# Written-out loop programs with fixed PSUM banks, and another placement of the image and key passes

### Which function is being tuned?

```python
# x (8, 56, 128), ctx (8, 1500, 96); two gates per layer
x  = x + tanh(g_xattn[0]) * cross_attention(x, ctx)        # 16 heads of 8, softmax over 1500
h  = layernorm(x)
# token attention (4 heads, one shared key/value of 32), then a router and 8 experts + 1 shared, top 2
h  = h + softmax(q(rms(h)) @ kc(rms(h)).T) @ vc(rms(h)) @ Wo.T
x  = x + tanh(g_ffn[0]) * (h + shared(rms(h)) + sum_e combine[e] * expert_e(rms(h)))
# layer 1: ternary weights, inputs rounded to integers by the largest |value| of the whole tensor
vis = bitnet(ctx, W_d2v); img = bitnet(vis, W_img)         # (8, 1500, 128) each
fused = bitnet(layernorm(x), W_txt)
for Wa in (W_att0, W_att1):
    kv = bitnet(img, Wa); k = cat(kv, kv)
    fused = fused + 0.1 * softmax(fused @ k.T / sqrt(128)) @ k
x  = x + tanh(g_xattn[1]) * bitnet(relu(bitnet(cat(fused, mean(img)), W_f1)), W_f2)
x  = x + tanh(g_ffn[1]) * spiking_ffn(layernorm(x))        # 5 steps, W_fc and W_proj
```

### Which lines change?

The ring of three banks and its tables give way to written-out programs. Pieces alternate between two banks, values, shifts and most features use the third; each wait is written at its place. The features of entry 4 move from block 6 to block 7, and their eviction from VectorE to ScalarE; the ternary weights of layer 1 are spread over slots 8 to 11 of block 6. All 8 image passes stand at the point "x1", the maximum over the images at "ln", the key passes at "rms1" to expert 0; the natural-layout keys of the first five passes use one bank instead of two.

```diff
-        RING, STB, PVB = 3, 3, 7
+        R0, R1, R2, STB, PVB = 0, 1, 2, 3, 7
...
-        VIS = {4: [0], 5: [1], 6: [2, 3, 4], 7: [5, 6, 7]}
-        SHARED, OWN = [0, 1, 2, 3, 5], [4, 6, 7]
+        VALUES, KEYS, TURN = (0, 1, 2, 6), (3, 4, 5), 7
+        LATE = ((10, 11), (12, 13), (14, 15), (16,), (17,), (18,), (19, 20))
...
+        OWN = 6
...
+        def piece_bank(i):
+
+            return R1 if i == 20 or (i < 16 and i % 2) else R0
+
+        def keys_bank(c):
+
+            return R1 if c == 1 else R2
+
+        def features_at(b, t):
+
+            if b in (4, 5) and t in (8, 9, 10):
+                return [(b - 4, t - 8)]
+            if b == 6 and t in KEYS:
+                return [(2, KEYS.index(t))]
+            if b == 6 and t in (8, 9, 10):
+                return [(3, t - 8)]
+            return [(4 + t // NC, t % NC)] if b == 7 else []
...
         IMG = B
-        BESIDE = {"x1": [0], "ln": [1], "rms1": [2], "q": [3], "s": [4], "pt": [5, 6], "o": [7], "out": [8],
-                  "rms2": [9], "logits": [10, 11], "gate": [12], 0: [13], 1: [14], 2: [15], 3: [16], 4: [17]}
+        BESIDE = {"x1": [0, 1, 2, 3, 4, 5, 6, 7], "ln": [8], "rms1": [9], "q": [10], "s": [11], "pt": [12], "o": [], "out": [13],
+                  "rms2": [], "logits": [14], "gate": [15], 0: [16], 1: [17]}
+        MQA_KV = 5
...
-                for n in VIS.get(b, ()):
-                    if n != 5:
+                if b in (4, 5):
+                    integers(b - 4)
+                if b == 6:
+                    integers(2)
+                    integers(3)
+                    integers(4)
+                    allsum("sabs_rest", slice(1, 7))
+                if b == 7:
+                    for n in range(5, 8):
                         integers(n)
-                if b == 6:
-                    integers(5)
-                    allsum("sabs_rest", slice(1, 7))
...
+            turn_max(0)
+            pe.wait_ge(S("mhl_ready"), 1)
+            keys(1, 0, keys_bank(0))
+            pe.wait_ge(S("s_maxed"), NS)
+            keys(1, 1, keys_bank(1))
+            pe.wait_ge(S("k2_ready"), NC + 1)
+            keys(1, 2, keys_bank(2))
...
-                pe.wait_ge(S("kvn_ready"), n * NC + (j + 1))
-                bank = 3 + (n * NC + j) % 2
+                pe.wait_ge(S("kvn_ready"), n * NC + (j + (2 if n <= MQA_KV else 1)))
+                bank = 4 if n < MQA_KV else 3 + (n * NC + j) % 2
...
+                    if b == 6 and t >= 8:
+                        if t == 8:
+                            dve.wait_ge(S("sabs_rest_all"), 1)
+                            ternary_scales(TERN[1:])
+                        for w in (("img", "txt"), ("att0", "att1"), ("f1",), ("f2",))[t - 8]:
+                            if w != "img":
+                                dve.wait_ge(S("tern_rest"), TERN.index(w) - 1)
+                            ternary(w).then_inc(S("tern_rest"), 1)
```

More of the change, by code:

```diff
@@ L222, in build @@
         PIECE = PAIRS[0:16] + [(3, c) for c in range(NC)] + PAIRS[16:18]
-        LEAD = [("K", 0, 0), ("K", 0, 1), ("K", 0, 2), ("P", 0, 0), ("P", 0, 1), ("Q", 0, 0), ("P", 0, 2), ("P", 0, 3),
[5 rows of a table removed]
-        EARLY = 4
-        FROM = [0, 1, 2, 2, 4, 4, 6, 6]
[L233 to L275, removed]
+        FROM = [0, 1, 2, 2, 4, 4, 6, 6]
@@ new lines, in build, with pieces_at @@
+        OWN = 6
+        QBANK = (STB, PVB, STB, PVB)
+        def pieces_at(b, t):
+            if t < TURN:
+                return [(b + 1, i) for i in (LATE if b else FIRST)[t]] if b + 1 < B else []
+            return [(b + 2, 2 * (t - TURN) + i) for i in range(2)] if b + 2 < B else []
+        def piece_bank(i):
[10 more added lines that the diff above has]
+            return [(4 + t // NC, t % NC)] if b == 7 else []
@@ L456, in _ @@
             pool.wait_ge(S("x1_ready"), 1)
[L457 removed]
+            pool.wait_ge(S("tern_rest"), len(TERN) - 1)
             beside("rms1")
@@ new lines, in keys_high, with query_group @@
+            def keys_high(n, c, bank):
+                act.wait_ge(S("k_made"), n * NC + c + 1)
+                if n >= 2:
+                    act.wait_ge(S(f"stacked{n % 2}"), 192 * (n // 2))
+                    act.wait_ge(S("s_made"), (n - 1) * NS)
+                act.activation(k12[n % 2][:, 0, CW * c:CW * c + CW], PS[:, bank, 0:CW], ACT.Copy)\
+                    .then_inc(S("k1_ready"), 1)
+            def query_group(g):
+                act.wait_ge(S("q_made"), g + 1)
+                act.activation(qsel[:, g, :], PS[0:96, QBANK[g], :], ACT.Identity, bias=bqs[0:96, g:g + 1],
+                               scale=DH ** -0.5)
+                act.activation(qf[g], PS[32:64, QBANK[g], :], ACT.Identity, bias=bqs[32:64, g:g + 1],
+                               scale=DH ** -0.5).then_inc(S("qf_ready"), 1)
@@ new lines, in values_out, with features_out @@
+            def values_out(n, j):
+                act.wait_ge(S("v_made"), n * 4 + j + 1)
+                if n >= 2:
+                    act.wait_ge(S("pv_made"), (n - 1) * NT)
+                act.activation(vs[n % 2][0:KT, 3 * j:3 * j + 3, :, 0:VW],
+                               PS[0:KT, R2, 0:384].rearrange("r (t g c) -> r t g c", t=3, g=VG),
+                               ACT.Copy).then_inc(S("v_ready"), 1)
+            def features_out(n, c):
+                act.wait_ge(S("vis_made"), n * NC + c + 1)
+                act.wait_ge(S("scaled"), NTH["ctx"])
+                act.activation(ctxf[:, n, CW * c:CW * c + CW], PS[:, features_bank(n, c), 0:CW], ACT.Identity,
+                               bias=bias("d2v"), scale=bit["ctx"]["s"]).then_inc(S("vis_ready"), 1)
@@ L531, in weights @@
                                ACT.Exp).then_inc(S("p_ready"), 1)
[L533 to L537, removed]
+            for c in range(NC):
+                keys_high(0, c, STB + 1 + c)
+            act.wait_ge(S("wa_loaded"), 16)
+            act.activation(bqs, wA("bq"), ACT.Copy, scale=DH ** -0.5).then_inc(S("bqs_ready"), 1)
+            act.wait_ge(S("bqs_ready"), 2)
+            for g in range(G):
+                query_group(g)
+            act.wait_ge(S("ones"), 1)
+            for j in range(4):
+                values_out(0, j)
+            for c in range(NC):
+                keys_high(1, c, keys_bank(c))
+            weights(0)
             for b in range(B):
@@ L541, in _ @@
                         weights(b * NT + t + 1)
-                    for u in SLOTS[b][t]:
-                        unit(u)
+                    if t in KEYS and b + 2 < B:
+                        keys_high(b + 2, KEYS.index(t), keys_bank(KEYS.index(t)))
+                    if t in VALUES and b + 1 < B:
+                        values_out(b + 1, VALUES.index(t))
+                    if b == 3 and t == 8:
+                        act.wait_ge(S("colsum_made"), 1)
+                        act.activation(T("d2v", 128)[DC:DC + 1, :], PS[DC:DC + 1, R2, 0:128], ACT.Copy, scale=1.0 / OFF)\
+                            .then_inc(S("colsum_ready"), 1)
+                    for n, c in features_at(b, t):
+                        if n < OWN:
+                            features_out(n, c)
             def feature(name, n, sc, bi, **kw):
@@ L696, in piece, with values @@
                     pe.wait_ge(S("k1_ready"), n * NC + c + 1)
-                mm(PS[:, bank, 0:CW], qb[n % 2][rows, 128 * block:128 * block + 128],
+                if i in (17, 18, 19):
+                    pe.wait_ge(S("s_maxed"), n * NS + i)
+                elif n * NS + i >= 2:
+                    pe.wait_ge(S("s_maxed"), n * NS + i - 1)
+                mm(PS[:, piece_bank(i), 0:CW], qb[n % 2][rows, 128 * block:128 * block + 128],
                    k12[n % 2][rows, 0, CW * c:CW * c + CW]).then_inc(S("s_made"), 1)
-            def values(n, j, bank):
+            def values(n, j):
@@ L701, in values, with features @@
                 for k in range(3):
                     lo = KT * (3 * j + k)
[L703 removed]
+                    last = mm(PS[0:KT, R2, 128 * k:128 * k + 128], ctxf[0:97, n, lo:lo + KT], wA("wv", 97))
                 last.then_inc(S("v_made"), 1)
[L706 removed]
+            def features(n, c):
                 pe.wait_ge(S("y_ready"), n + 1)
[L708 to L711 removed]
@@ new lines, in features, with turn_max, query_group @@
+                mm(PS[:, features_bank(n, c), 0:CW], T("d2v", 128)[0:97], f16view(yq[n % 2], CW * c, CW, 97))\
+                    .then_inc(S("vis_made"), 1)
+            def turn_max(n):
+                pe.wait_ge(S("v_ready"), n * 4 + 4)
+                pe.wait_ge(S("mneg_ready"), n + 1)
+                pe.transpose(PS[0:NB, R2, 0:128], mneg[:, :], ident).then_inc(S("m_turned"), 1)
+            def query_group(g):
+                if g == 1:
+                    pe.wait_ge(S("qn_ready"), 1)
+                elif g >= 2:
+                    pe.wait_ge(S("qf_ready"), g - 1)
```

(238 more changed lines are left out.)

112 lines of the change are left out of this document (8 added, 104 removed), and 5 rows, old and new, of the table LEAD.

### What did one profiled run look like?

The page is one execution under the profiler, slowest core; times in us unless marked ns, Lnnn a source line. Parts: engine busy times, 40 slices in busy tenths (PEclk is TensorE's granted clock), DMA queues, the critical chain, the costliest instruction groups (busy, mean ns, idle before and its releaser), DMA issues.

```text
span 489.9 us, 8846 instructions
## 1 busy us (share of the span) xinstructions
PE 373.1 (76%) x3613; PEld 221.3 (45%) x3613; DVE 302.6 (62%) x589; ACT 215.7 (44%) x300; POOL 67.4 (14%) x69
## 2 busy tenths in 40 slices
PE   3989999999999999619955554779953778985390
PEld 1235565656566656306522332546531246662150
DVE  3667698798967777395796536254462255654427
ACT  2623566655666677606234241667501244343020
POOL 3790011202014222111030001000000000000100
PEclk9987999999999999957979775889995899998665
DMA  8944041416050514000000000000000000000000
GB/s 214 226 101 96 1 104 56 106 52 157 3 157 9 148 26 133 2 1 2 1 0 1 0 1 0 0 2 1 0 0 0 1 0 2 3 1 0 0 1 21
DMA packets 6874, 19.98 MB, mean 41 GB/s; under 512 B 2001, under 2 KB 2129, under 8 KB 6545
## 3 DMA queue, kind: packets, MB, share of 16 engines
q1 hardware_dynamic: 6834, 19.42, 15.9%
HBM read 9.90 MB, written 0.26 MB: 21 GB/s over the span
## 4 chain that ended last, share of the span: by engine, by line
PE 63%; DVE 21%; ACT 8%; issue 5%; POOL 1%; ACTq 0%; POOLq 0%; DVEq 0%
PE PS L667 59%; DVE mxp L1102 6%; ACT ctxf L547 4%; PE PS L974 2%; DVE sm L1131 2%; DVE ctxf L1122 1%; DVE o L1347 1%; PE PS L673 1%; DVE tq L1057 1%; PE PS L869 1%; DVE sm L1378 1%; DVE nat L1041 1%; ACT yq L621 1%; DVE fusb L1434 1%; DVE tmp L1056 1%
## 5 line engine op out<-in xcount | busy, mean ns | idle before, releaser
L1102 DVE TENSOR_REDUCE mxp<-PS 128x1 f32<-128x500 f32 x168 | 105.8, 670 | 21.5 <-PE PS L667 20.3
L529 ACT ACTIVATE arena<-PS 125x896 f32<-125x896 f32 x96 | 87.8, 917 | 36.9 <-PE PS L667 36.6
L667 PE MATMUL PS<-arena 125*32 125x112 f32 x1536 | 59.0, 273 | 3.6 <-DVE o L1137 3.2
L667 PE MATMUL PS<-qd,arena 98*125 98x224 f16 x384 | 57.5, 274 | 0.0
L667 PEld LDWEIGHTS PS<-arena 125*32 125x32 f32 x1536 | 34.9, 112 | 35.4 <-issue 16.8
L667 PE MATMUL PS<-yq,tq 128*128 128x500 f16 (+1 forms) x72 | 31.9, 445 | 23.5 <-DVE ctxf L1122 13.2
L667 PEld LDWEIGHTS PS<-qd,arena 98*125 98x125 f16 x384 | 41.0, 141 | 10.5 <-issue 8.4
L547 ACT ACTIVATE ctxf<-PS,wa,sm 128x1500 f32<-128x1500 f32 x16 | 25.6, 1599 | 39.1 <-PE PS L667 39.1
L667 PE MATMUL PS<-turned,wb 128*128 128x512 f32 (+1 forms) x80 | 31.1, 512 | 9.0 <-ACT tmp L645 3.3
L667 PE MATMUL PS<-wa,ctxf 97*125 97x128 f32 x192 | 30.2, 294 | 0.6 <-DVE mxp L1102 0.4
L511 ACT ACTIVATE arena<-PS 125x384 f32<-125x384 f32 x32 | 15.7, 490 | 33.0 <-PE PS L667 33.0
(11 more groups left out here) (218 smaller groups left out, 555.5 us busy)
## 6 DMA issues: line engine op xcount, KB each, us to landing
arena<-k SPq DMA_DIRECT2D x48, 93.8 KB, 2.2
arena<-spare SPq DMA_DIRECT2D x48, 93.8 KB, 2.2
wb<-in_b SPq DMA_DIRECT2D x6, 722.0 KB, 4.5
ctxf<-in_ctx SPq DMA_DIRECT2D x3, 1125.0 KB, 20.9
ctxf<-in_ctx SPq DMA_DIRECT2D x2, 562.5 KB, 9.5
wa<-in_a SPq DMA_DIRECT2D x1, 333.5 KB, 9.0
x<-in_x SPq DMA_DIRECT2D x1, 256.0 KB, 2.7
qd<-mhl SPq DMA_DIRECT2D x16, 1.8 KB
```

The costliest lines, as they stand in the source:

```text
L529: act.activation(pt[k % 3][0:KT, :].rearrange("r (k n) -> r k n", k=2), PS[0:KT, STB + 2 * (k % 2):STB + 2 * (k % 2) + 2, 0:448], ACT.Exp) ...
L667: return pe.matmul(out, lhsT, rhs, start=start, stop=stop, **kw)
L1102: dve.tensor_reduce(mxp[:, n % 2, NC * block + c:NC * block + c + 1], PS[:, BANK[u], 0:CW], AX.X, ALU.max)\
```

### How long did it take before?

| what | us |
|---|---|
| median of 3 runs | 501.82 |
| the profiled execution, its own time | 491.65 |
| its span | 489.9 |
| PE busy in the span | 373.1 (76%) |
| DVE busy | 302.6 (62%) |
| ACT busy | 215.7 (44%) |
| PE busy of 55 to 205 us (loop) | 145.9 of 150 |
| PE busy of 205 to 230 us | 11.5 of 25, granted clock 0.59 |
| PE busy of 255 to 305 us | 27.2 of 50 |

### Faster or slower?

Slower: a run takes 6.9% more time than it did.

The changed kernel took 532.13 us (median of 4 runs, 526.9 to 534.18) beside 500.74 us for the kernel before: 1.0695 times as long, 95% interval 1.0527 to 1.0864, about 31 us. The forecast had the direction, but 515 us and a range that ended at 526.

The account below looks back on a forecast made before the run. The prediction held that the tail decides, not the loop: tail +39 - 17 - 8 = +14 us, with the loop's -1, +13. It forecast 515 us, 80% between 504 and 526, with 0.82 for slower by over 1%.

Parts of the forecast that it names:

- Nothing from the fixed banks, perhaps 1 us in the lead: Loop: fixed banks leave TensorE's products as they are; perhaps 1 us lost where the second key projection waits.
- the bound of the loop: Loop, 55 to 205 us: TensorE is busy 24.5 us of every 25 us.
- The token chain stands still for seven image passes of 3.39 us, 24 us: Tail: eight image passes stand on VectorE ahead of the residual; the token chain waits for seven, about 24 us.
- up to 9 us for the low clock: Tail: if the burst of image passes runs at the low clock, it costs up to 9 us more.
- 7 us for the root behind the maximum over images: Tail: the maximum over the images runs on GpSimd ahead of the normalisation's root; 7 us added, with TensorE idle.
- Two key passes ahead of the token scores: Tail: with two key passes ahead, the token scores start near 304 us instead of 265, +39 in all.
- Given back: 17 us to the first expert, 7.6 in the experts: Tail: fewer passes between scores and first expert give back 17 us; three experts freed of key passes, 7.6 us.
- Net gain about 1 us in blocks 6 and 7: Loop's end: output copy some 4 us earlier, but block 7 gets 12 features instead of 9; net about 1 us.
- forecast 14: Whole tail: +39 for the later token scores, -17 and -8 given back, sum +14 us.

### Why was the prediction right in direction and wrong in size?

The main cause of the 31 us: both halves of the change cost about 20 us alone, and the new order of blocks 6 and 7 gives a part back. The new placement of the passes alone in the old kernel took 517.43 us beside 496.94 (ratio 1.041), the fixed banks alone 522.18 beside 496.94 (ratio 1.040). In both losses an engine is made to wait in a fixed order, and the lower level of TensorE's clock adds to it: 6.8 us in the image passes, some 12 us in the lead and block 0. Each kernel was profiled twice; numbers are of the first profiles where nothing else is said.

- "Nothing from the fixed banks, perhaps 1 us in the lead": this step failed. The output copy of block 0, the loop's first, started at 83.75 us instead of 67.17 (84.33 and 70.50 in the second profiles); with the fixed banks alone it started at 81.75. The forecast read the bound of the loop from the stretch from 55 to 205 us, where TensorE is busy 24.3 of 25 us on the mean (the forecast says 24.5), and took it for the whole loop. In the lead, the work ahead of block 0, TensorE isn't the bound: the score pieces that it makes wait for VectorE, which takes each piece's maximum in 0.67 us before its PSUM bank is free again. With three banks VectorE takes seven maxima without a stop; with one or two both engines stop at every hand-over. TensorE stands still 0.77 us between pieces, the granted clock is 0.50 (1.2 GHz) from 26 to 68 us, and block 0 runs at that level. With products of no use in those waits and in one wait ahead of them, and banks and order unchanged, the clock stayed at full, the copy came at 70.95 us and the kernel took 519.95 us instead of 532.13. So some 12 us of the loop's loss go with the clock. The rest, 3.8 us beside the first profile of the kernel before and 0.5 beside the second, isn't split further: it holds the waits and the added products, and both profiles of the kernel before have stretches at the lower clock too. With products in the lead's waits alone the clock was at 0.98 from 34 to 44 us, fell again as block 0 began, and the copy came at 82.33 us: the waits behind the lead's first ones count too. The Trainium skill, page "TensorE: Matmul & The Clock Gate", section "A second HAM failure mode: psum-queue depth-cycling", describes short idle gaps between groups of products, made by cycling through PSUM banks, with which the clock swings between its two levels. The traces here agree that the low level came with such gaps; but in the changed kernel the clock didn't swing, it stayed low for 42 us.
- "The token chain stands still for seven image passes of 3.39 us, 24 us": the mechanism was right, the term was too small, and this is the larger part of what the tail lost beyond the forecast. From the last output copy to the residual it took 41.81 us instead of 8.70, 33.1 more. The 3.39 us were measured from the first pass to the second, where TensorE came busy from the output projection; in a row of eight passes the clock fell during the second, and the later passes took 4.53 us. With TensorE kept busy in the passes they took 3.33, at a clock of 0.98, and the stretch was 6.8 us shorter. So the 33.1 us are some 24.7 for passes at the full clock, near the 24 that were forecast, 6.8 for the clock, and 1.7 because the passes began later behind the last copy (10.17 us instead of 8.50). The forecast named up to 9 us for the low clock and left it out of the likeliest case, though the third pass in the trace of the kernel before already had its products 0.42 us apart instead of 0.22.
- "7 us for the root behind the maximum over images": 9.2 us more from the residual to the normalisation, GpSimd standing 7.17 us between the two instructions. Right, and 2 us short because the last largest value (1.72 us) also stands in that way.
- "Two key passes ahead of the token scores" (8 us, 39 less 24 less 7): 8.3 us more from the normalisation to the scores, as forecast.
- "Given back: 17 us to the first expert, 7.6 in the experts" (three times 2.51 is 7.5): 15.1 and 9.3 us. Right in sum.
- "Net gain about 1 us in blocks 6 and 7", 4 us earlier less three more features in block 7: 5.7 us, 11 in the second profiles. The term was too small. Block 6 alone became 9.5 us shorter (9.3 in the second profiles): the sum over partitions ran as soon as its input was there, and VectorE's wait fell from 7.32 to 0.49 us, where the forecast counted some 4. Block 7 became 3.8 us longer in the first pair of profiles and 1.7 shorter in the second.

Sum of the tail: 33.1 + 9.2 + 8.3 - 15.1 - 9.3 = 26.2 us, forecast 14. With the loop's 16.6 + 1.8 - 5.7 = 12.7 instead of -1, that is the measured 39 us between the residuals behind the experts in the two first profiles. In the medians and between the second spans (496.2 and 527.5) it is 31 us; the first profiled execution of the kernel before, 491.65 us, lies at the low end of its times, 491 to 509.

What stays open: why the clock falls in the lead in one execution and not in another of the same program, so that the run with products ahead of that place can have kept its clock by chance; and how much of the 26 us of burst that stay at full clock (35.05 less 8.70) could be hidden by putting VectorE's residual ahead of it. The products that it adds were there some 31 us before it started, but that order wasn't tried.

### What carries over to other kernels?

A ring of buffers that seems needless in a loop's busy stretch can be needed in its lead: read the bound of each stretch where the change acts, and count there how many buffers the slower engine needs. When a change makes TensorE wait for short spells again and again, price its other work at the lower clock too, not only the waits. Work that was spread into the gaps of a latency chain can cost its full length when it is gathered ahead of that chain on the same engines, and its duration in the gap isn't its duration in a row.

### What did the runs show that was not expected?

- The granted clock differed between executions of the same program: the kernel before kept 1.00 up to 32 us in one profile and fell to 0.50 at 24 us in the other, 3.3 us at block 0. The kernel's times run from 491 to 509 us; the clock's chance is a candidate for that spread, not shown to be all of it.
- Work of no use made a kernel faster: six products behind each image pass made the burst 6.8 us shorter, and short ones in the lead and block 0 brought the kernel from 532.13 to 519.95 us.
- After a maximum over partitions GpSimd's next arithmetic came 7.17 us late in the changed kernel, and an all-reduce after arithmetic came 5.93 us late in the kernel before, each time while GpSimd waited for nothing that the profile shows. In the eleven profiles such gaps run from 6.8 to 8.9 us behind an all-reduce and from 5.6 to 6.4 us ahead of one. The Trainium skill, "GPSIMD Engine Reference", section 2.1 "Instruction dispatch", gives about 6 us for the first call of freshly loaded code, with no instruction visible. The gaps ahead of an all-reduce agree with that, those behind one are longer, and no run shows that loading code is their cause.
